# Row transfers of B and C begun by GpSimd instead of SyncE, with the engines' orders relaid

## The edit

The steps `bl` and `cl` move unaltered from SyncE's list to a new list that GpSimd runs, and keep their waits; SyncE keeps all other transfers in an order of its own. The lists of TensorE, ScalarE and VectorE hold the same steps as before, in places in another order (for TensorE the first differences are `gm2.2.0@0` ahead of `gm1.0.1@1`, and `wc.3.1@0` ahead of two turns). Cut to its core:

```diff
...
 SP_ORDER = """
-load.1@1 load.0@1 spill@0 load.0@2 load.1@2 sx.0.2@0 bcw.0@0 bl.0@0 sx.1.3@0 bcw.1@0 cl.0@0 bl.1@0 cl.1@0 bcw.2@0
-sx.2.2@0 sx.2.0@0 sx.2.3@0 sx.2.1@0 bl.2@0 bl.4@0 cl.2@0 bl.3@0 bl.5@0 cl.3@0 cl.5@0 cl.4@0 sx.3.1@0 sx.3.2@0 sx.3.0@0
-bl.6@0 sx.3.3@0 bl.8@0 cl.6@0 bl.7@0 bl.9@0 spill@1 cl.7@0 cl.8@0 bcw.0@1 bl.0@1 cl.9@0 sx.0.2@1 back@0 sx.1.3@1
...
+load.1@1 load.0@1 spill@0 load.0@2 load.1@2 sx.0.2@0 bcw.0@0 sx.1.3@0 bcw.1@0 bcw.2@0 sx.2.2@0 sx.2.0@0 sx.2.3@0
+sx.2.1@0 sx.3.1@0 sx.3.0@0 sx.3.2@0 sx.3.3@0 spill@1 back@0 bcw.0@1 sx.0.2@1 sx.1.3@1 bcw.1@1 sx.2.2@1 sx.2.3@1
+bcw.2@1 sx.2.0@1 sx.2.1@1 sx.3.1@1 sx.3.0@1 sx.3.3@1 sx.3.2@1 spill@2 load.1@3 load.0@3 bcw.0@2 bcw.1@2 bcw.2@2
...
+POOL_ORDER = """
+bl.0@0 cl.0@0 bl.1@0 cl.1@0 bl.3@0 bl.2@0 bl.4@0 cl.3@0 bl.5@0 cl.2@0 cl.4@0 cl.5@0 bl.6@0 cl.6@0 bl.8@0 bl.7@0 bl.9@0
+cl.7@0 cl.8@0 cl.9@0 bl.0@1 cl.0@1 cl.1@1 bl.1@1 bl.2@1 bl.3@1 cl.3@1 cl.2@1 bl.5@1 bl.4@1 cl.5@1 bl.6@1 cl.4@1 bl.7@1
+cl.7@1 cl.6@1 bl.8@1 cl.8@1 bl.9@1 bl.0@2 cl.9@1 cl.0@2 bl.2@2 bl.1@2 cl.1@2 cl.2@2 bl.3@2 bl.5@2 bl.4@2 cl.4@2 cl.3@2
...
+        def packed(s, q, n):
+
+            return scr[s, q, :, :].rearrange("r n -> (r n)")[0:2 * N_STATE * n].rearrange("(r m) -> r m", m=4 * n)
+
...
-                def rows(s, u, tiles, base, landed):
-
...
-                do = {"load": load, "spill": spill, "back": back, "store": store, "bcw": bcw, "bl": bl, "cl": cl, "sx": spread}
+                do = {"load": load, "spill": spill, "back": back, "store": store, "bcw": bcw, "sx": spread}
...
+                def rows(s, u, tiles, base, landed):
+
+                    q = u if u < 2 else 2 + (u - 2) // 4
+                    n = LEN[BRANCH[q][0]]
+                    pool.wait_ge(scr_written, 16 * (3 * s + min(q, 2) + 1))
+                    if u < 2:
+                        src = packed(s, q, n)[base // 4:base // 4 + 4, :].unsqueeze(0).broadcast_to([32, 4, 4 * n])
+                        nc.gpsimd.dma_start(tiles[u][:, 0:4 * n], src).then_inc(landed[u], 16)
+                    else:
+                        g = (u - 2) % 4
+                        src = scr[s, q, base + 4 * g:base + 4 * g + 4, 0:n].unsqueeze(0).broadcast_to([32, 4, n])
+                        nc.gpsimd.dma_start(tiles[u % 2][:, 0:n], src).then_inc(landed[u % 2], 16)
+
+                def bl(s, u):
+
+                    if u >= 2 or s:
+                        pool.wait_ge(db_done, N_UNIT * s + u - 1)
+                    rows(s, u, b_t, 0, b_in)
+
+                def cl(s, u):
+
+                    if u >= 2 or s:
+                        pool.wait_ge(hc_done, last_use(s, u - 2) if u >= 2 else last_use(s - 1, u + 8))
+                    rows(s, u, c_t, N_STATE, c_in)
+
+                do = {"bl": bl, "cl": cl}
                 nc.gpsimd.memset(pad[:, :, :, :], 0.0).then_inc(s_zero, 1)
+                for kind, s, a in program(POOL_ORDER):
+                    do[kind](s, *a)
```

More of the change, by code:

```diff
@@ L119 @@
 SP_ORDER = """
-load.1@1 load.0@1 spill@0 load.0@2 load.1@2 sx.0.2@0 bcw.0@0 bl.0@0 sx.1.3@0 bcw.1@0 cl.0@0 bl.1@0 cl.1@0 bcw.2@0
-sx.2.2@0 sx.2.0@0 sx.2.3@0 sx.2.1@0 bl.2@0 bl.4@0 cl.2@0 bl.3@0 bl.5@0 cl.3@0 cl.5@0 cl.4@0 sx.3.1@0 sx.3.2@0 sx.3.0@0
-bl.6@0 sx.3.3@0 bl.8@0 cl.6@0 bl.7@0 bl.9@0 spill@1 cl.7@0 cl.8@0 bcw.0@1 bl.0@1 cl.9@0 sx.0.2@1 back@0 sx.1.3@1
-bcw.1@1 bl.1@1 cl.1@1 cl.0@1 sx.2.2@1 bcw.2@1 bl.2@1 cl.2@1 sx.2.1@1 sx.2.0@1 sx.2.3@1 bl.3@1 cl.3@1 bl.5@1 bl.4@1
-cl.5@1 cl.4@1 sx.3.1@1 sx.3.0@1 sx.3.2@1 sx.3.3@1 bl.6@1 bl.7@1 spill@2 bl.8@1 cl.6@1 cl.7@1 load.0@3 bl.9@1 load.1@3
@@ L125 @@
[L125 to L129, removed]
@@ L130 @@
-store.0@2 store.1@2 store.0@3 store.1@3
+load.1@1 load.0@1 spill@0 load.0@2 load.1@2 sx.0.2@0 bcw.0@0 sx.1.3@0 bcw.1@0 bcw.2@0 sx.2.2@0 sx.2.0@0 sx.2.3@0
+sx.2.1@0 sx.3.1@0 sx.3.0@0 sx.3.2@0 sx.3.3@0 spill@1 back@0 bcw.0@1 sx.0.2@1 sx.1.3@1 bcw.1@1 sx.2.2@1 sx.2.3@1
+bcw.2@1 sx.2.0@1 sx.2.1@1 sx.3.1@1 sx.3.0@1 sx.3.3@1 sx.3.2@1 spill@2 load.1@3 load.0@3 bcw.0@2 bcw.1@2 bcw.2@2
+sx.0.2@2 sx.1.3@2 sx.2.0@2 sx.2.1@2 sx.2.3@2 sx.2.2@2 store.0@0 store.1@0 back@1 sx.3.1@2 sx.3.0@2 sx.3.2@2 sx.3.3@2
+bcw.0@3 sx.0.2@3 bcw.1@3 sx.1.3@3 sx.2.2@3 bcw.2@3 sx.2.3@3 sx.2.0@3 sx.2.1@3 sx.3.0@3 sx.3.1@3 sx.3.3@3 sx.3.2@3
@@ new lines @@
+store.0@1 store.1@1 back@2 store.0@2 store.1@2 store.0@3 store.1@3
+"""
+POOL_ORDER = """
+bl.0@0 cl.0@0 bl.1@0 cl.1@0 bl.3@0 bl.2@0 bl.4@0 cl.3@0 bl.5@0 cl.2@0 cl.4@0 cl.5@0 bl.6@0 cl.6@0 bl.8@0 bl.7@0 bl.9@0
+cl.7@0 cl.8@0 cl.9@0 bl.0@1 cl.0@1 cl.1@1 bl.1@1 bl.2@1 bl.3@1 cl.3@1 cl.2@1 bl.5@1 bl.4@1 cl.5@1 bl.6@1 cl.4@1 bl.7@1
+cl.7@1 cl.6@1 bl.8@1 cl.8@1 bl.9@1 bl.0@2 cl.9@1 cl.0@2 bl.2@2 bl.1@2 cl.1@2 cl.2@2 bl.3@2 bl.5@2 bl.4@2 cl.4@2 cl.3@2
+cl.5@2 bl.6@2 bl.8@2 bl.7@2 cl.6@2 cl.7@2 cl.9@2 bl.9@2 cl.8@2 bl.0@3 bl.1@3 cl.0@3 bl.2@3 cl.1@3 cl.3@3 bl.3@3 cl.2@3
@@ L131 @@
+cl.4@3 bl.4@3 bl.5@3 cl.5@3 bl.6@3 bl.7@3 cl.6@3 bl.9@3 bl.8@3 cl.7@3 cl.8@3 cl.9@3
 """
@@ L139 @@
[L139 to L158, removed]
@@ L189 @@
-down.0.1.3@2 down.0.1.4@2 bo.0@3 up.0.1.8@2 gm1.1.0@3 bo.1@3 gm2.1.0@3 down.0.1.5@2 down.0.1.6@2 down.0.1.7@2
+wc.1.2@0 wc.1.3@0 wc.2.2@0 wc.2.3@0 gm1.2.0@0 wc.3.0@0 gm2.2.0@0 gm1.0.1@1 comb@0 wc.3.2@0 turn.1.0.0@0 turn.1.0.1@0
+wc.3.1@0 turn.1.0.2@0 turn.1.0.3@0 wc.3.3@0 up.1.0.0@0 up.1.0.1@0 up.1.0.2@0 down.1.0.0@0 down.1.0.1@0 gm1.2.1@0
+up.1.0.3@0 up.1.0.4@0 down.1.0.2@0 gm2.2.1@0 down.1.0.3@0 up.1.0.5@0 up.1.0.6@0 down.1.0.4@0 up.1.0.7@0 turn.1.1.0@0
+down.1.0.5@0 turn.1.1.1@0 turn.1.1.2@0 down.1.0.6@0 turn.1.1.3@0 up.1.0.8@0 down.1.0.7@0 up.1.1.0@0 down.1.0.8@0
@@ new lines @@
+gm1.0.0@1 up.1.1.1@0 up.1.1.2@0 down.1.1.0@0 down.1.1.1@0 up.1.1.3@0 gm1.3.0@0 down.1.1.2@0 gm2.0.0@1 up.1.1.4@0
+up.1.1.5@0 down.1.1.3@0 down.1.1.4@0 up.1.1.6@0 up.1.1.7@0 up.1.1.8@0 down.1.1.5@0 gm2.3.0@0 gm2.0.1@1 down.1.1.6@0
+down.1.1.7@0 down.1.1.8@0 gm1.3.1@0 gm2.3.1@0 f1@0 f2@0 f3@0 v.0@0 yi.0@0 conv.0.0@1 v.1@0 conv.0.1@1 bc.0@0 bc.1@0
+conv.0.2@1 conv.0.3@1 v.2@0 conv.0.4@1 bc.2@0 z@0 red.0@0 red.1@0 conv.0.5@1 conv.1.0@1 conv.1.1@1 conv.1.2@1 cen.0@0
+conv.1.3@1 conv.1.4@1 conv.1.5@1 var.0@0 gm1.2.0@1 conv.2.0@1 gm2.2.0@1 yi.1@0 red.2@0 turn.1.0.0@1 turn.1.0.1@1
@@ new lines @@
+red.3@0 turn.1.0.2@1 cen.1@0 turn.1.0.3@1 conv.2.1@1 up.1.0.0@1 up.1.0.1@1 var.1@0 up.1.0.2@1 up.1.0.3@1 conv.3.0@1
+v.3@0 yi.2@0 conv.2.2@1 conv.2.3@1 conv.2.4@1 conv.2.5@1 red.4@0 conv.3.1@1 conv.3.2@1 conv.3.3@1 conv.3.4@1
+conv.3.5@1 red.5@0 gm1.0.0@2 gm1.2.1@1 down.1.0.0@1 down.1.0.1@1 gm2.0.0@2 up.1.0.4@1 up.1.0.5@1 down.1.0.2@1
+up.1.0.6@1 gm2.2.1@1 turn.1.1.0@1 turn.1.1.1@1 down.1.0.3@1 turn.1.1.2@1 turn.1.1.3@1 down.1.0.4@1 up.1.0.7@1
+up.1.0.8@1 up.1.1.0@1 up.1.1.1@1 red.6@0 down.1.0.5@1 down.1.0.6@1 down.1.0.7@1 down.1.0.8@1 gm1.0.1@2 red.7@0
@@ new lines @@
+gm2.0.1@2 up.1.1.2@1 down.1.1.0@1 down.1.1.1@1 up.1.1.3@1 up.1.1.4@1 up.1.1.5@1 cen.2@0 down.1.1.2@1 down.1.1.3@1
+up.1.1.6@1 up.1.1.7@1 yi.3@0 up.1.1.8@1 down.1.1.4@1 down.1.1.5@1 down.1.1.6@1 gm1.3.0@1 down.1.1.7@1 down.1.1.8@1
+var.2@0 conv.0.0@2 red.8@0 gm1.3.1@1 gm2.3.0@1 conv.0.1@2 conv.0.2@2 gm2.3.1@1 f1@1 red.9@0 f2@1 f3@1 bc.0@1 bc.1@1
+conv.0.3@2 v.0@1 conv.0.4@2 conv.0.5@2 v.1@1 red.10@0 v.2@1 conv.1.0@2 conv.1.1@2 red.11@0 conv.1.2@2 cen.3@0
+conv.1.3@2 var.3@0 yi.0@1 red.0@1 red.1@1 bc.2@1 yi.1@1 conv.1.4@2 cen.0@1 conv.1.5@2 var.0@1 conv.2.0@2 bo.0@0
@@ new lines @@
+gm1.2.0@2 conv.2.1@2 bo.1@0 conv.2.2@2 z@1 conv.2.3@2 red.2@1 gm2.2.0@2 conv.2.4@2 conv.2.5@2 red.3@1 turn.1.0.0@2
+turn.1.0.1@2 cen.1@1 turn.1.0.2@2 turn.1.0.3@2 yi.2@1 up.1.0.0@2 up.1.0.1@2 var.1@1 up.1.0.2@2 v.3@1 up.1.0.3@2
+conv.3.0@2 conv.3.1@2 gm1.1.0@0 conv.3.2@2 conv.3.3@2 conv.3.4@2 conv.3.5@2 red.4@1 gm1.1.1@0 gm1.2.1@2 down.1.0.0@2
+down.1.0.1@2 gm2.2.1@2 up.1.0.4@2 up.1.0.5@2 up.1.0.6@2 down.1.0.2@2 red.5@1 up.1.0.7@2 up.1.0.8@2 down.1.0.3@2
+down.1.0.4@2 down.1.0.5@2 turn.1.1.0@2 turn.1.1.1@2 down.1.0.6@2 turn.1.1.2@2 turn.1.1.3@2 down.1.0.7@2 down.1.0.8@2
@@ new lines @@
+up.1.1.0@2 up.1.1.1@2 up.1.1.2@2 up.1.1.3@2 up.1.1.4@2 up.1.1.5@2 down.1.1.0@2 down.1.1.1@2 down.1.1.2@2 down.1.1.3@2
+gm1.3.0@2 up.1.1.6@2 up.1.1.7@2 up.1.1.8@2 down.1.1.4@2 down.1.1.5@2 down.1.1.6@2 gm2.3.0@2 down.1.1.7@2 down.1.1.8@2
+red.6@1 red.7@1 gm1.3.1@2 cen.2@1 gm2.3.1@2 yi.3@1 var.2@1 z@2 f1@2 f2@2 f3@2 gm2.1.0@0 gm1.0.1@3 gm1.0.0@3 bc.0@2
+gm2.1.1@0 red.8@1 gm2.0.0@3 turn.0.0.0@0 turn.0.0.1@0 red.9@1 turn.0.0.2@0 turn.0.0.3@0 bc.1@2 turn.0.1.0@0
+turn.0.1.1@0 bc.2@2 up.0.0.0@0 up.0.0.1@0 up.0.0.2@0 up.0.0.3@0 down.0.0.0@0 down.0.0.1@0 gm2.0.1@3 up.0.0.4@0
@@ new lines @@
+up.0.0.5@0 v.0@2 down.0.0.2@0 down.0.0.3@0 turn.0.1.2@0 turn.0.1.3@0 down.0.0.4@0 v.1@2 up.0.0.6@0 up.0.0.7@0
+up.0.0.8@0 up.0.1.0@0 up.0.1.1@0 red.10@1 down.0.0.5@0 down.0.0.6@0 down.0.0.7@0 down.0.0.8@0 up.0.1.2@0 up.0.1.3@0
+red.11@1 up.0.1.4@0 up.0.1.5@0 cen.3@1 down.0.1.0@0 down.0.1.1@0 down.0.1.2@0 up.0.1.6@0 up.0.1.7@0 v.2@2 yi.0@2
+up.0.1.8@0 red.0@2 red.1@2 down.0.1.3@0 down.0.1.4@0 var.3@1 down.0.1.5@0 down.0.1.6@0 down.0.1.7@0 down.0.1.8@0
```

(58 more changed lines are left out.)

194 lines of the change are left out of this document (56 added, 138 removed).

## The program it belongs to

```python
def _ssm(x, xw, dtw, dtb, Al, Dv, g, be):
    ...
    xd = jnp.einsum('bdl,kd->blk', x, xw)
    dts = xd[..., :R_DT]
    Bs = xd[..., R_DT:R_DT + n]
    Cs = xd[..., R_DT + n:]
    delta = jax.nn.softplus(jnp.einsum('blr,dr->bld', dts, dtw) + dtb)
    A = -jnp.exp(Al)
    ...
    dA = jnp.exp(delta[..., None] * A)
    dBx = delta[..., None] * Bs[:, :, None, :] * xt[..., None]

    def step(h, inp):
        da, dbx, c = inp
        h = h * da + dbx
        return (h, jnp.einsum('bdn,bn->bd', h, c))
...
x = x + _L0_conv_ref(_gn(x), ...)
x = x + _L1_conv_ref(_gn(x), ...)
x = x + _L2_conv_ref(_gn(x), ...)
x = x + _L3_conv_ref(_gn(x), ...)
```

## The kernel as it stood

| | before |
|---|---|
| time, median of 3 runs (lowest to highest) | 847.93 us (845.13 to 850.09) |
| the profiled execution: time, span of the slowest core | 851.72 us, 849.9 us |
| busy: TensorE matmul / VectorE / ScalarE / GpSimd | 731.3 (86%) / 723.4 (85%) / 544.1 (64%) / 1.8 us (0%) |
| chain that ended last: TensorE / VectorE / issue / transfers / ScalarE | 32 / 28 / 18 / 11 / 10% |
| queue of SyncE: data moved, share of 16 engines' span | 77.50 MB, 36.7% |
| granted TensorE clock, mean of each core | 0.928 to 0.948 |

### Its profile

One profiled execution on the slowest core, in us unless ns is written; L12 is line 12 of the kernel. 1 busy time (PEld: TensorE's weight loads), 2 busy tenths in 40 slices (PEclk: granted clock), 3 DMA queues, 4 the chain that ended last, 5 costly groups with the idle time before them and its releaser, 6 DMA issues.

```text
span 849.9 us, 11261 instructions; the slowest of 8 cores (838.1 to 849.9 us)
## 1 busy us (share of the span) xinstructions
PE 731.3 (86%) x4164; PEld 495.7 (58%) x4164; DVE 723.4 (85%) x670; ACT 544.1 (64%) x1095; POOL 1.8 (0%) x5
## 2 busy tenths in 40 slices
...
GB/s 222 133 1 1 77 71 202 62 72 152 81 95 72 122 178 58 47 180 153 48 41 57 128 101 141 135 89 92 0 112 131 129 58 144 141 76 1 20 20 39
...
## 3 DMA queue, kind: packets, MB, share of 16 engines
q1 hardware_dynamic: 29708, 77.50, 36.7%
...
## 4 chain that ended last, share of the span: by engine, by line
PE 32%; DVE 28%; issue 18%; DMA 11%; ACT 10%; SPq 2%; DVEq 0%; ACTq 0%
DVE hb L1571 12%; PE ps L906 8%; PE ps L928 7%; DMA dx_t<-dx 6%; DVE hb L1587 5%; PE ps L871 4%; DVE hb L1553 4%; DMA b_t<-scr 3%; PE ps L842 2%; PE ps L884 2%; ACT da L1293 2%; DVE ys L1452 2%; PE ps L1025 2%; ACT da L1288 2%; PE ps L962 1%
## 5 line engine op out<-in xcount | busy, mean ns | idle before, releaser
L1571 DVE TENSOR_TENSOR_SCAN hb<-da,hb 128x1570 f32<-128x1570 f32 (+2 forms) x88 | 286.0, 3275 | 5.1 <-ACT da L1288 3.5
L928 PEld LDWEIGHTS ps<-down_k,ys 121*128 121x128 f32 x1152 | 141.8, 197 | 29.4 <-DVE ys L1452 11.5
L928 PE MATMUL ps<-down_k,ys 121*128 121x66 f32 (+2 forms) x1152 | 145.9, 280 | 15.0 <-DVE ys L1452 12.4
L906 PE MATMUL ps<-xt,up_k 123*121 123x256 f32 (+2 forms) x512 | 149.8, 434 | 10.3 <-ACT ys L1202 5.5
L842 PE MATMUL ps<-pad,conv_w 128*128 128x392 f32 x432 | 151.2, 497 | 1.1 <-ACT pad L1182 1.1
L1293 ACT ACTIVATE da<-dx_t,a_neg 128x784 f32<-128x784 f32 x128 | 114.0, 942 | 49.0 <-DVE hb L1571 30.2
L1587 DVE TENSOR_TENSOR hb<-hb,c_t 128x3136 f32<-128x3136 f32 (+1 forms) x48 | 143.5, 3008 | 0.2
L1202 ACT ACTIVATE ys<-ps 121x512 f32<-121x512 f32 x144 | 84.0, 593 | 79.9 <-PE ps L906 61.8
L1553 DVE TENSOR_TENSOR hb<-dx_t,b_t 128x3136 f32<-128x3136 f32 x32 | 109.0, 3418 | 13.2 <-PE ps L1025 5.0
L842 PEld LDWEIGHTS ps<-pad,conv_w 128*128 128x128 f32 x432 | 80.7, 190 | 61.3 <-issue 5.2
L906 PEld LDWEIGHTS ps<-xt,up_k 123*121 123x121 f32 x512 | 83.8, 192 | 54.1 <-ACT ys L1202 23.5
...
...
## 6 DMA issues: line engine op xcount, KB each, us to landing
dx_t<-dx SPq DMA_DIRECT2D x32, 784.0 KB, 12.4
b_t<-scr SPq DMA_DIRECT2D x36, 392.0 KB, 4.4
c_t<-scr SPq DMA_DIRECT2D x36, 392.0 KB, 4.4
...
xa<-in_x SPq DMA_DIRECT2D x6, 392.0 KB, 4.8
xb<-xs SPq DMA_DIRECT2D x3, 784.0 KB, 4.5
out<-xb SPq DMA_DIRECT2D x6, 392.0 KB, 3.5
...
```

The lines of the kernel that those rows point to most:

```text
L906: mm = nc.tensor.matmul(out[0:KP, at:at + len(tiles) * P], up_k[1 - p][0:KP + 2, 4 * a + b, :], x16[0:KP + 2, pa[0]:pa[-1] + 1:2, pb[0]:pb ...
L928: mm = nc.tensor.matmul(img(ps[:, reg, 0:17 * WW])[:, h + h0:h + h1, w + w0:w + w1], ys[0:KP, y % NY, at + n * P:at + (n + 1) * P], down_k ...
L1571: nc.vector.tensor_tensor_scan(h, a, b, 0.0, ALU.mult, ALU.add).then_inc(scan_done, 1)
```

## On the chip

The kernel now needs 2.3% more time.

The change made the kernel slower: the ratio to the kernel before is 1.0229 (95% interval 1.0193 to 1.0264). The executions that the ratio compares have a median of 867.7 us (864.85, 866.07, 869.35 and 873.33) against 848.49 us. Ratios here, and the medians beside them, leave out executions in which a die ran at a lower clock; for the move alone this leaves one execution, and for the move alone with more scratch space two, so those two have no interval.

A forecast was written before the change was run, and what follows sets the result against it. No single engine was taken to bound the kernel (VectorE 85% busy, TensorE 86%); the chain passes between them and transfers in SyncE's one queue. Sum: 848 - 4.2 - 6 + 4, about 842 us, range 828 to 856 us.

The forecast's parts named there:

- Added cost: 80 transfers move to GpSimd: 4 us for slower starts and spreads sharing transfer engines, most being issued well ahead.
- The way to the slower side: GpSimd's transfers land later; a quarter of VectorE's 64 B and C products wait 1 us each: about 854 us, slower 0.23.
- Rows pass the spreads: Row loads in their own queue pass dx_t spreads of 784 KB; ceiling 18.1 us off two chain pieces.
- the two pieces of the chain of 13.82 and 13.12 us: Loads of B rows landing late behind dx_t spreads, against a 4.4 us median; excess 18.1 us, taken as a ceiling.
- The gain of 4.2 + 6 us: VectorE's 4.2 us idle for B rows taken whole, plus about 6 us, a quarter of 23.5 us of dx_t waits.
- 23.5 us of waits for dx_t: Idle time for dx_t: VectorE 4.8 us and ScalarE 18.7 us; a quarter, about 6 us, counted as gained.
- The relaid orders, counted as nought: The four relaid orders: no row of the profile prices them, so counted as nought, with a wide range.

The follow-up runs named there:

- the move alone: Against the kernel before: GpSimd begins the row loads in SyncE's old order, TensorE, ScalarE and VectorE keep their orders, 256 bytes of scratch space; 865.68 us.
- the move alone with more scratch space: Row loads begun by GpSimd in SyncE's old order, other engines' orders as before, scratch space 1024 instead of 256 bytes; 846.74 and 847.72 us.
- SyncE alone: Changed kernel's orders on TensorE, ScalarE and VectorE, but SyncE begins all transfers, row loads merged in where ready; 856.29 us, ratio 1.0091 to the kernel before.

## Review

### Why the prediction was wrong

Predicted were 842 us, 828 to 856; measured a ratio of 1.0229, 867.7 us. The main cause is a limit that the prediction did not have: the kernel gives GpSimd's transfers 256 bytes of scratch space, and with them one row load is in flight at a time. Raised to 1024 bytes, with nothing else changed, the kernel took 849.6 us, ratio 1.0004 (0.9983 to 1.0026).

- **Added cost, the step that failed.** The prediction charged 4 us for slower starts and for transfer engines shared with the spreads (the transfers of dx_t that SyncE begins). In place of it VectorE's idle time for rows rose from 3.1 to 19.8 us on the mean core, by 16.7 us. The reason given, that most loads are issued well ahead of use because two buffers alternate, no longer held: up to four loads had been in flight before, and now each waits for the landing of the one ahead (45.4 of 79 starts come 0.2 to 0.4 us after it). In bursts that is 3.65 us a load in place of about 0.6 us, and beside spreads up to 12 us on the slowest core. With 16.7 us for the 4 and no gain, the prediction's own sum gives 848 + 16.7, about 865 us.
- **The way to the slower side.** It had each transfer land later and a quarter of 64 products wait 1 us, 854 us. The direction was right and the mechanism was not: the loads land sooner after their issue, 3.4 us against 4.4, and the delay stands before the issue. It falls on few places: waits of 10.7 and 6.3 us make up 17.0 of 21.0 us on the slowest core.
- **Rows pass the spreads, a second step that failed.** The gain rested on a queue of their own letting the row loads overtake spreads that were issued ahead of them. In the changed kernel the two pieces of the chain of 13.82 and 13.12 us did not come back, but there the loads are also held to one at a time. With the move alone and 1024 bytes, where up to four are in flight, a load of B rows, begun just behind two spreads, still is a piece of 14.59 us of the chain, and 11.0 of 80 row loads on the mean core take over 8 us to land, 10.0 before.
- **The gain of 4.2 + 6 us.** The prediction took as gone the 4.2 us that VectorE sat idle for rows of B, and a quarter of 23.5 us of waits for dx_t, which left out another 11.8 us of ScalarE's. No gain clear of noise came, even without the limit. With 1024 bytes and the relaid orders VectorE still waits 4.0 us for rows and 4.2 us for dx_t (3.1 and 2.3 before), and the time is that of before. With the move alone and 1024 bytes two executions took 846.74 and 847.72 us, about 1.5 us under the kernel before, too few to call it a gain. ScalarE's waits for dx_t fell from 30.0 to 17.3 us on the mean core with the relaid orders and 1024 bytes, but not with the move alone and 1024 bytes (31.4 us). Nor did the time follow them: other waits took their place, and ScalarE's idle time in all was 291.6 us against 288.2 before.
- **The relaid orders, counted as nought.** With 1024 bytes the move and the relaid orders together tie with before, and with 256 bytes the move alone already took 865.68 us in one execution, so nothing near the 2.3% came from them. Under 256 bytes the order of GpSimd's own list mattered: sorted by the times at which buffers and rows were ready, the kernel took 857.07 us, ratio 1.0107.

Still open is why the sorted list regains only half, and what the relaid orders cost with SyncE alone (856.29 us, with a merged list of my own).
